# First weight chunk of a decoder kernel loaded in two transfers, with the residual's scaling moved in the order

## The chip, the cores and the metric

The kernel runs on the 8 cores of one Trainium2 chip. Two cores share a batch row of four; each computes both halves of its row through the retention layers and writes one half of the tokens. The cores don't talk to each other. The metric is device time in microseconds, of the slowest core.

## The reference, cut to what matters

```python
x = x + attn_stack(layernorm(x))        # two layers, below
x = x + smooth_quant_expert(layernorm(x), gate_up, down)
x = x + moe_ffn(layernorm(x))           # 2048 shared + 256 routed
...
for i in range(2):                      # attn_stack
    xn = layer_norm(x, g, b)
    q, k, v = xn @ Wq[i], xn @ Wk[i], xn @ Wv[i]      # 8 heads of 64
    y = group_norm(((q @ k.T) * decay_mask) @ v)
    ret = (silu(xn @ Wg[i]) * y) @ Wo[i] + x
    x = gelu(layer_norm(ret) @ W1[i] + b1[i]) @ W2[i] + b2[i] + ret
```

x is (4, 512, 512) in fp32. The inner stack normalises what is already normalised, so the kernel takes both normalisations of its first input in one pass.

## The kernel before

Every large product is done as three TensorE products of fp32r parts: each operand is split into a high part (a rounded copy) and a low part (the full value less the high part). Weights come from HBM in chunks of 1 MB into `rawA` (named raw_in in the profile), two buffers, and are split into `WA` (w_in); the output weights go the same way through `rawB` (raw_out) into `WB`. A chunk of the retention layers holds the q, k, v and g columns of two heads. Work is ordered by hand on every engine, by items: item 0 is chunk 0 on the first 256 tokens, item 1 is chunk 1 on the same tokens, and only then come the second 256 tokens of both.

The start is a chain of its own. SP issues x's first two blocks (`x_loaded0`, `x_loaded1`), chunk 0 (`raw_in0`), x's second half (`x_loaded2`), six small constants (`masks_loaded`), chunk 1 (`raw_in1`), and then the output weights, b2 and chunk 2. VectorE normalises the two blocks (`input_rows`), scales them into the residual (`input_resid`), and takes the low parts of chunk 0 behind ScalarE's high parts (`first_split_in` on both). TensorE turns the rows, runs dummy products (`warm_up`), and waits for the low parts and for the split of x (`ln_split`) before `kv_rows` of item 0.

Chunk 1 is split by three engines. GpSimd takes high and low part of its first 1024 columns (`split_in` on GpSimd: L1630 and L1659), ScalarE and VectorE the rest. On GpSimd this stands ahead of everything else in item 0:

```python
pool.wait_ge(s["ln_low"], KT // 2)
split_in(chunk_of(0, SPLIT_IN_AT[0]))       # chunk 1, behind raw_in1
input_pow(HT, range(HT))                    # L1644, behind VectorE's in_var_eps
...                                         # then v_low (L1672), kr_low (L1678) of item 0
```

On VectorE, item 0 has `v_decayed`, the low part of q, `input_var` of the second half (L1163, L1165, L1168) and the low part of k (`k_low`) in this order. TensorE's item 0 is k and v (`kv_rows`), q, the turn of k, four dummy products, `scores` (L394, waits for `k_low`), g, and `key_state` (L381, waits for `v_low` and `kr_low`).

Of the kernel before, what the change touches and what calls it, by code (L numbers as in the profile page):

```python
# [43 lines left out]
WSPLIT = 1024  # L44
# [8 lines left out]

SIGNALS = """
consts_loaded masks_loaded b2_loaded x_loaded0 x_loaded1 x_loaded2 x0_loaded qw_loaded qctx_loaded out_stored consts_set ident_copied
raw_in0 raw_in1 raw_out0 raw_out1
wa_hi_rest wa_lo_rest wa_hi_first wa_lo_first wb_hi wb_lo
norm_stats norm_aggr in_inverse norm_eps norm_pow in_scale ln_rows ln_turned ln_affine ln_high ln_low
a_kv a_kturned a_q a_g a_state a_diag a_values a_summed a_turned a_out
# [8 lines left out]
qr_row qr_copied q_out q_deq q_silu q_act q_turned2 q_first q_picked  # L68
x2_first x2_second x2_picked x2_added x2_added_pool m_rows m_turned m_hi m_low
m_gate m_up m_silu m_prod m_ghi m_glow m_out m_routed m_final  # L70
r_hi r_low r_logits r_copied r_top r_gap r_exp r_den r_rden r_w2 r_comb
""".split()


def decoder_kernel(nc, x, wa_attn, wb_attn, wa_ffn, wb_ffn, params, b2, consts, decay,
                   q_w, q_ctx, wa_mlp, wb_mlp, router, own_half, out):
    f32, f32r, bf16 = mybir.dt.float32, mybir.dt.float32r, mybir.dt.bfloat16
    ALU = mybir.AluOpType
    ACT = mybir.ActivationFunctionType
    AX = mybir.AxisListType  # L80

    with ExitStack() as ctx:
# [13 lines left out]
        WA = sb("w_in", [P, 2, 2, 2048], f32r)  # L96
        WB = sb("w_out", [P, 2, 2, 2048], f32r)
        rawA = sb("raw_in", [P, 2, 2048], f32)
# [164 lines left out]
        def _(sp):  # L263
            x_rows = x.rearrange("(t p) n -> p t n", p=P)

            def load_in(g):
                if g >= 2:
                    sp.wait_ge(s["wa_lo_rest"], g - 1)
                    sp.wait_ge(s["wa_lo_first"], g - 1)
                stage, c = divmod(g, CHUNKS)  # L270
                src = (wa_mlp[g - WEIGHT_CHUNKS] if g >= WEIGHT_CHUNKS else
                       (wa_ffn if stage % 2 else wa_attn)[stage // 2 * CHUNKS + c])
                sp.dma_start(rawA[:, g % 2, :], src).then_inc(s[f"raw_in{g % 2}"], 16)
# [8 lines left out]

            for t in range(HT):
                sp.dma_start(X[:, t, :], x_rows[:, t, :]).then_inc(s[f"x_loaded{t}"], 16)
            load_in(0)
            sp.dma_start(X[:, HT:TT, :], x_rows[:, HT:TT, :]).then_inc(s["x_loaded2"], 16)
            for dst, src in ((dec[:, :, :, :, :].rearrange("p a b c d -> p (a b c d)"), decay),
                             (ident2[:, :], consts[:, P:P + HEAD]), (mask[:, 0:HALF], consts[:, P + HEAD:P + HEAD + HALF]),
# [25 lines left out]
        def _(pe):  # L314
# [476 lines left out]
            def warm_up(o, n):  # L791

                for _ in range(n):
                    pe.matmul(o[:, :], warm[:, 0:P], warm[:, :], start=True, stop=True)  # L794
# [4 lines left out]
            for t in range(HT):  # L799
                pe.wait_ge(s["ln_rows"], t + 1)  # L800
                for k in range(KT):
                    at_ = k % 2 * HALF + t * P
                    mm = pe.transpose(bank[ATTN_LN_BANKS[k // 2]][:, at_:at_ + P], xn[:, t, k * P:(k + 1) * P], ident[:, :])
                    if k % 2 and t == HT - 1:
                        mm.then_inc(s["ln_turned"], 1)
            warm_up(bank[0], 18)
            for l in range(LAYERS):
                for i in range(NI):
                    attn_item(l, i)
# [22 lines left out]
        def _(act):  # L832
# [5 lines left out]

            def first_split_in():

                act.wait_ge(s["raw_in0"], 16)
                act.activation(WA[:, 0, 0, 0:WSPLIT], rawA[:, 0, 0:WSPLIT], ACT.Copy).then_inc(s["wa_hi_first"], 1)
                act.activation(WA[:, 0, 0, WSPLIT:2048], rawA[:, 0, WSPLIT:2048], ACT.Copy).then_inc(s["wa_hi_rest"], 1)

            def split_in(g):
# [228 lines left out]
        def _(dve):  # L1074
# [59 lines left out]
            def ln_split(stage, h, part=range(0, KT, 2)):  # L1134

                ln = 2 * stage + h
                for k in part:
                    dve.wait_ge(s["ln_affine"], KT * ln + k + 2)
                    dve.tensor_copy(XT[:, 0, k:k + 2, half_cols(h)], xtmp[:, k:k + 2, :]).then_inc(s["ln_high"], 1)
                    dve.wait_ge(s["ln_high"], KT // 2 * ln + k // 2 + 1)  # L1140
                    low(XT[:, 1, k:k + 2, half_cols(h)], xtmp[:, k:k + 2, :], XT[:, 0, k:k + 2, half_cols(h)]).then_inc(s["ln_low"], 1)

            def first_split_in():

                dve.wait_ge(s["wa_hi_first"], 1)
                low(WA[:, 0, 1, 0:WSPLIT], rawA[:, 0, 0:WSPLIT], WA[:, 0, 0, 0:WSPLIT]).then_inc(s["wa_lo_first"], 1)
                split_in(0)
# [23 lines left out]
            def input_rows(idx, src, part):  # L1171

                cols = slice(part[0], part[-1] + 1)
                dve.wait_ge(s["norm_pow"], idx + 1)
                dve.tensor_tensor(in_both[:, cols], in_rstd[:, 0, cols], in_rstd[:, 1, cols], ALU.mult).then_inc(s["in_scale"], 1)
                dve.wait_ge(s["in_scale"], idx + 1)
                for t in part:
                    ins = dve.tensor_scalar(xn[:, t, :], src[:, t, :], mv[:, t, 0:1], in_both[:, t:t + 1], ALU.subtract, ALU.mult)
                ins.then_inc(s["ln_rows"], 1)
# [372 lines left out]

            def combine():
                dve.wait_ge(s["r_exp"], 1)
                dve.tensor_scalar(rt[:, 2, :], rt[:, 1, :], 1.0, None, ALU.add).then_inc(s["r_den"], 1)
                dve.wait_ge(s["r_den"], 1)
                dve.reciprocal(rt[:, 3, :], rt[:, 2, :]).then_inc(s["r_rden"], 1)
                dve.wait_ge(s["r_rden"], 1)
                dve.tensor_tensor(rt[:, 4, :], rt[:, 1, :], rt[:, 3, :], ALU.mult).then_inc(s["r_w2"], 1)
                dve.wait_ge(s["r_w2"], 1)  # L1560
                dve.tensor_tensor(rt[:, 5, :], rt[:, 3, :], rt[:, 4, :], ALU.add).then_inc(s["r_comb"], 1)
                dve.wait_ge(s["r_comb"], 1)

            def mlp_item(j):
                if 1 <= j and j + 1 < MLP:
# [23 lines left out]
                input_var(t, (t,))  # L1589
            for t in range(HT):  # L1590
                input_rows(t, X, (t,))
            for t in range(HT):
                input_resid(t, X, (t,))
            first_split_in()
            ln_split(0, 0)
            dve.wait_ge(s["x_loaded2"], 16)
            input_stats(HT, resid(1), range(HT))
            for l in range(LAYERS):
# [225 lines left out]
```

## Time and profile before

| | us |
|---|---|
| median of 3 runs | 525.63 |
| lowest, highest | 525.57, 573.52 |
| the profiled execution | 525.25 |
| its span on the slowest core (core 4) | 523.5 |
| its span on the fastest core (core 2) | 521.6 |

The span runs from the first to the last instruction of a core; 1.75 us of the profiled time lie around it. All times below are from the start of the span. TensorE is busy for 95% of the span, VectorE for 69%, GpSimd for 46%, ScalarE for 40%.

### The profile page before, as it was taken

The page shows a single profiled execution, that of the slowest core. Times are in us where ns is not written, and L with a number is a line of the kernel's source. Part 1 is how long each engine was busy: PE and PEld are TensorE (multiplying, and loading weights), DVE is VectorE, ACT ScalarE, POOL GpSimd, SP SyncE. Part 2 cuts the span into 40 slices and gives each one's busy share as a digit, 9 for nine tenths or more (in the row PEclk, how much of TensorE's full clock was granted, in tenths as well). Part 3 has the DMA queues.
Part 4 walks back from the last instruction along what each step waited for, and adds up shares of the span by engine and source line. Part 5 has one row for each costly group of instructions (what it writes and reads, how often), then busy time and mean ns, then how long its engine had stood idle before and what let it go on. Part 6 is the DMA issues. An engine that isn't in the chain of part 4 may idle for free.

```text
span 523.5 us, 8806 instructions; the slowest of 8 cores (521.6 to 523.5 us)
## 1 busy us (share of the span) xinstructions
PE 498.4 (95%) x3511; PEld 439.1 (84%) x3514; DVE 363.4 (69%) x579; ACT 207.2 (40%) x395; POOL 240.8 (46%) x178
## 2 busy tenths in 40 slices
PE   7799999999999999999999899999999888999997
PEld 3688999888999988989999899899985545999986
DVE  5757766768666166767666786577487985699883
ACT  3245455473333133454544645143421541352320
POOL 1522753673453264226725732652553701574751
PEclk9999999999999999999999999999999999999999
DMA  8503202525223020013107284204023000063521
GB/s 219 211 1 101 102 1 64 179 83 158 84 82 100 21 80 1 1 41 99 65 0 241 78 274 153 100 4 159 1 82 120 1 1 1 1 233 130 185 98 40
DMA packets 10344, 47.07 MB, mean 90 GB/s; under 512 B 1728, under 2 KB 2112, under 8 KB 5952
## 3 DMA queue, kind: packets, MB, share of 16 engines
q1 hardware_dynamic: 10016, 46.42, 26.6%
q8 instruction: 28, 0.46, 0.3%
q10 hardware_dynamic: 288, 0.09, 0.1%
q14 instruction: 12, 0.10, 0.1%
HBM read 45.99 MB, written 0.52 MB: 89 GB/s over the span
## 4 chain that ended last, share of the span: by engine, by line
PE 72%; DVE 9%; POOL 7%; issue 7%; ACT 3%; DMA 1%; SPq 0%; POOLq 0%; ACTq 0%; DVEq 0%
PE bank L202 21%; PE bank L204 20%; PE bank L203 20%; PE bank L437 2%; PE bank L394 2%; POOL ffn_hidden L1630 1%; DMA resid<-x_rows_dram 1%; POOL w_in L1659 1%; PE bank L421 1%; POOL w_in L1650 1%; POOL y_rstd L1634 1%; PE bank L444 1%; PE bank L381 1%; PE bank L794 1%; POOL rstd L1639 1%
## 5 line engine op out<-in xcount | busy, mean ns | idle before, releaser
L202 PE MATMUL bank<-x_turned,w_in 128*128 128x256 f32 x528 | 152.1, 288 | 0.4 <-issue 0.4
L204 PE MATMUL bank<-x_turned,w_in 128*128 128x256 f32 x528 | 149.8, 284 | 0.0
L203 PE MATMUL bank<-x_turned,w_in 128*128 128x256 f32 x528 | 149.8, 284 | 0.0
L202 PEld LDWEIGHTS bank<-x_turned,w_in 128*128 128x128 f32 x528 | 101.5, 192 | 3.6 <-DVE w_in L1083 1.0
L203 PEld LDWEIGHTS bank<-x_turned,w_in 128*128 128x128 f32 x528 | 101.6, 192 | 0.7
L1630 POOL TENSOR_TENSOR ffn_hidden<-hidden,one 128x512 fp32r<-128x512 f32 x41 | 49.8, 1217 | 113.1 <-ACT hidden L969 77.4
L204 PEld LDWEIGHTS bank<-x_turned,w_in 128*128 128x128 f32 x528 | 101.6, 192 | 0.0
L1083 DVE TENSOR_TENSOR ffn_hidden<-hidden,ffn_hidden 128x512 fp32r<-128x512 f32 x41 | 55.5, 1362 | 47.7 <-POOL ffn_hidden L1630 47.7
L202 PE MATMUL bank<-w_out,ffn_hidden 128*128 128x512 f32 x164 | 64.8, 395 | 0.0
L203 PE MATMUL bank<-w_out,ffn_hidden 128*128 128x512 f32 x164 | 64.1, 391 | 0.0
L204 PE MATMUL bank<-w_out,ffn_hidden 128*128 128x512 f32 x164 | 63.9, 390 | 0.0
L1659 POOL TENSOR_TENSOR w_in<-raw_in,w_in 128x1024 fp32r<-128x1024 f32 x24 | 62.5, 2603 | 1.9
L969 ACT ACTIVATE hidden<-bank,params 128x256 f32<-128x256 f32 x64 | 30.2, 474 | 71.3 <-PE bank L204 71.2
L1630 POOL TENSOR_TENSOR w_in<-raw_in,one 128x1024 fp32r<-128x1024 f32 x24 | 45.9, 1912 | 11.8 <-DMA raw_in<-wa_attn_dram 8.6
L1083 DVE TENSOR_TENSOR w_in<-raw_in,w_in 128x1024 fp32r<-128x1024 f32 x24 | 45.0, 1880 | 1.1 <-ACT w_in L849 0.8
L855 ACT ACTIVATE w_out<-raw_out 128x1024 fp32r<-128x1024 f32 (+2 forms) x25 | 30.0, 1199 | 25.5 <-PE bank L204 25.5
L1083 DVE TENSOR_TENSOR w_out<-raw_out,w_out 128x1024 fp32r<-128x1024 f32 (+2 forms) x27 | 37.6, 1391 | 1.9 <-ACT w_out L855 1.8
L202 PE MATMUL bank<-w_in,x_turned 128*128 128x256 f32 x128 | 37.6, 293 | 1.0 <-DVE x_turned L1083 0.7
L204 PEld LDWEIGHTS bank<-w_out,ffn_hidden 128*128 128x128 f32 x164 | 30.8, 188 | 6.7
L203 PE MATMUL bank<-w_in,x_turned 128*128 128x256 f32 x128 | 36.1, 282 | 0.0
L204 PE MATMUL bank<-w_in,x_turned 128*128 128x256 f32 x128 | 36.1, 282 | 0.0
L202 PEld LDWEIGHTS bank<-w_out,ffn_hidden 128*128 128x128 f32 x164 | 30.9, 188 | 6.1 <-issue 0.4
(234 smaller groups left out, 915.7 us busy)
## 6 DMA issues: line engine op xcount, KB each, us to landing
raw_in<-wa_mlp_dram SPq DMA_DIRECT2D x9, 1024.0 KB, 7.6
raw_in<-wa_attn_dram SPq DMA_DIRECT2D x8, 1024.0 KB, 7.3
raw_in<-wa_ffn_dram SPq DMA_DIRECT2D x8, 1024.0 KB, 9.6
raw_out<-wb_ffn_dram SPq DMA_DIRECT2D x8, 1024.0 KB, 6.8
raw_out<-wb_mlp_dram SPq DMA_DIRECT2D x9, 512.0 KB, 4.9
raw_out<-wb_attn_dram SPq DMA_DIRECT2D x8, 256.0 KB, 3.9
quant_area_attn<-quant_w_dram SPq DMA_DIRECT2D x1, 1024.0 KB, 6.7
quant_area_attn<-x_rows_dram SPq DMA_DIRECT2D x1, 1024.0 KB, 11.9
```

The lines of the kernel that those rows point to most:

```text
L202: pe.matmul(out_, wh, vh, start=start, stop=False)
L203: pe.matmul(out_, wh, vl, start=False, stop=False)
L204: return pe.matmul(out_, wl, vh, start=False, stop=stop)
L381: mm = pe.matmul(bank[4][:, 0:4 * HEAD], kR[:, part, t, :], v, start=(t, part) == (0, 0), stop=(t, part) == (HT - 1, 1))
L394: mm = pe.matmul(bank[2 + r][:, j * HALF:HALF + j * P], kT[rows, n % 2, kp, keys], qT[rows, n % 2, qp, rest], start=(kp, qp) == (0, 0), st ...
L421: mm = pe.matmul(o[:, rest], vH[:, n % 2, t, r, :, :].rearrange("p s n -> p (s n)"), S_diag[:, r, 0, cols], start=t == 0 and h == 0, stop= ...
L437: mm = pe.matmul(bank[5][:, at_:at_ + HEAD], yT[:, r, t * P:(t + 1) * P], centre[:, :], start=True, stop=True)
L855: act.activation(WB[:, g % 2, 0, 0:n], rawB[:, g % 2, 0:n], ACT.Copy).then_inc(s["wb_hi"], 1)
L969: act.activation(hid[:, ft, :], bank[ft][:, 0:HALF], ACT.Gelu_apprx_tanh, bias=b1[:, l * CHUNKS + c, ft:ft + 1]).then_inc(s["f_gelu"], 1)
L1083: return dve.tensor_tensor(dst, full, f(hi), ALU.subtract)
L1630: return pool.tensor_tensor(hi, full, one[:, 0:1].to_broadcast([P, n]), ALU.mult)
L1659: pool.tensor_tensor(WA[:, g % 2, 1, 0:WSPLIT], rawA[:, g % 2, 0:WSPLIT], f(WA[:, g % 2, 0, 0:WSPLIT]), ALU.subtract).then_inc(s["wa_lo_fi ...
```

## The change

SP now issues chunk 0 as two transfers, columns 0 to 1023 (new semaphore `raw_first`) and 1024 to 2047 (`raw_in0`), waits for the first of the two to land, and goes on with x's second half only then. ScalarE takes the high part of the first columns behind `raw_first` alone. VectorE's two `input_resid` stand behind `first_split_in` and `ln_split`. Eighteen dummy products ahead of item 0 become twelve. Four semaphores of the router's weights become one with counts, which leaves VectorE's instructions there as they were.

```diff
             for t in range(HT):
                 sp.dma_start(X[:, t, :], x_rows[:, t, :]).then_inc(s[f"x_loaded{t}"], 16)
-            load_in(0)
+            sp.dma_start(rawA[:, 0, 0:WSPLIT], wa_attn[0][:, 0:WSPLIT]).then_inc(s["raw_first"], 16)
+            sp.dma_start(rawA[:, 0, WSPLIT:2048], wa_attn[0][:, WSPLIT:2048]).then_inc(s["raw_in0"], 16)
+            sp.wait_ge(s["raw_first"], 16)
             sp.dma_start(X[:, HT:TT, :], x_rows[:, HT:TT, :]).then_inc(s["x_loaded2"], 16)
...
-            warm_up(bank[0], 18)
+            warm_up(bank[0], 12)
...
+                act.wait_ge(s["raw_first"], 16)
+                act.activation(WA[:, 0, 0, 0:WSPLIT], rawA[:, 0, 0:WSPLIT], ACT.Copy).then_inc(s["wa_hi_first"], 1)
                 act.wait_ge(s["raw_in0"], 16)
-                act.activation(WA[:, 0, 0, 0:WSPLIT], rawA[:, 0, 0:WSPLIT], ACT.Copy).then_inc(s["wa_hi_first"], 1)
                 act.activation(WA[:, 0, 0, WSPLIT:2048], rawA[:, 0, WSPLIT:2048], ACT.Copy).then_inc(s["wa_hi_rest"], 1)
...
+            first_split_in()
+            ln_split(0, 0)
             for t in range(HT):
                 input_resid(t, X, (t,))
-            first_split_in()
-            ln_split(0, 0)
             dve.wait_ge(s["x_loaded2"], 16)
```

On SP's queue, the start of the program stood like this before (raw_in is a weight chunk, resid is x, the five names between are the small constants):

```order
L284 DMA resid<-x_rows_dram 128x512 x2
L273 DMA raw_in<-wa_attn_dram 128x2048
L286 DMA resid<-x_rows_dram 128x2x512
L291 DMA decays<-decays_dram 128x64
L291 DMA ident_stacked<-consts_dram 128x64
L291 DMA causal<-consts_dram 128x256
L291 DMA causal<-consts_dram 128x128
L291 DMA router_raw<-router_w_dram 128x32
L291 DMA own_half<-own_half_dram 128x2
L273 DMA raw_in<-wa_attn_dram 128x2048
```

And now, on the same queue at the same place (the wait for raw_first stands between the rows L286 and L288; a wait alone has no row):

```order
L284 DMA resid<-x_rows_dram 128x512 x2
L285 DMA raw_in<-wa_attn_dram 128x1024
L286 DMA raw_in<-wa_attn_dram 128x1024
L288 DMA resid<-x_rows_dram 128x2x512
L293 DMA decays<-decays_dram 128x64
L293 DMA ident_stacked<-consts_dram 128x64
L293 DMA causal<-consts_dram 128x256
L293 DMA causal<-consts_dram 128x128
L293 DMA router_raw<-router_w_dram 128x32
L293 DMA own_half<-own_half_dram 128x2
L273 DMA raw_in<-wa_attn_dram 128x2048
```

Nothing changes places; one row became two, and all behind it, chunk 1 in the last row among it, stands behind a wait.

On VectorE, between the normalised rows and the statistics of x's second half, it was:

```order
L1178 TENSOR_SCALAR x_rows<-resid,mean_var,in_both 128x512 [waits in_scale]
L1185 TENSOR_SCALAR resid<-resid,mean_var,in_rstd 128x512 [waits ln_rows] x2
L1083 TENSOR_TENSOR w_in<-raw_in,w_in 128x1024 [waits wa_hi_first]
L1083 TENSOR_TENSOR w_in<-raw_in,w_in 128x1024 [waits wa_hi_rest]
L1139 CAST x_turned<-x_affine 128x2x256 [waits ln_affine]
L1083 TENSOR_TENSOR x_turned<-x_affine,x_turned 128x2x256 [waits ln_high]
L1139 CAST x_turned<-x_affine 128x2x256 [waits ln_affine]
L1083 TENSOR_TENSOR x_turned<-x_affine,x_turned 128x2x256 [waits ln_high]
L1152 BN_STATS stats<-resid 128x6 [waits x_loaded2]
```

Now on VectorE, same place, with line numbers three higher:

```order
L1181 TENSOR_SCALAR x_rows<-resid,mean_var,in_both 128x512 [waits in_scale]
L1086 TENSOR_TENSOR w_in<-raw_in,w_in 128x1024 [waits wa_hi_first]
L1086 TENSOR_TENSOR w_in<-raw_in,w_in 128x1024 [waits wa_hi_rest]
L1142 CAST x_turned<-x_affine 128x2x256 [waits ln_affine]
L1086 TENSOR_TENSOR x_turned<-x_affine,x_turned 128x2x256 [waits ln_high]
L1142 CAST x_turned<-x_affine 128x2x256 [waits ln_affine]
L1086 TENSOR_TENSOR x_turned<-x_affine,x_turned 128x2x256 [waits ln_high]
L1188 TENSOR_SCALAR resid<-resid,mean_var,in_rstd 128x512 [waits ln_rows] x2
L1155 BN_STATS stats<-resid 128x6 [waits x_loaded2]
```

The two scalings of the residual went from ahead of the split to behind it.

## Rows read from the trace of the kernel before

**Rows 1.** All cores: span and mean granted TensorE clock, cores 2 and 4.

```profile
core 2: 521.6 us, clock 1.000
...
core 4: 523.5 us, clock 0.996
```

**Rows 2.** Timeline of SP's queue, core 4: start, duration, instruction.

```profile
1.64 0.43 SPq L273 DMA_DIRECT2D raw_in<-wa_attn_dram  x1
2.12 0.43 SPq L286 DMA_DIRECT2D resid<-x_rows_dram  x1
...
6.84 0.71 SPq L273 DMA_DIRECT2D raw_in<-wa_attn_dram  x1
```

**Rows 3.** DMA issues at 1.2, 6.8, 58.4 and 86.8 us: size, us to landing.

```profile
resid<-x_rows_dram SPq DMA_DIRECT2D x1, 256.0 KB, 5.7
...
raw_in<-wa_attn_dram SPq DMA_DIRECT2D x1, 1024.0 KB, 10.9
...
raw_in<-wa_ffn_dram SPq DMA_DIRECT2D x1, 1024.0 KB, 5.9
...
raw_out<-wb_ffn_dram SPq DMA_DIRECT2D x1, 1024.0 KB, 7.7
```

**Rows 4.** Timeline, core 4, 9 to 16 us: start, duration, instruction, [idle before].

```profile
9.94 1.00 DVE L1185 TENSOR_SCALAR resid<-resid,mean_var,in_rstd 128x512 f32<-128x512 f32 x2
10.01 1.06 ACT L842 ACTIVATE w_in<-raw_in 128x1024 fp32r<-128x1024 f32 x1 [6.85 <-DMA raw_in<-wa_attn_dram]
...
10.57 4.05 PE L794 MATMUL bank<-warm 128*128 128x512 bf16 x18
10.97 1.04 ACT L843 ACTIVATE w_in<-raw_in 128x1024 fp32r<-128x1024 f32 x1
11.10 2.36 DVE L1083 TENSOR_TENSOR w_in<-raw_in,w_in 128x1024 fp32r<-128x1024 f32 x2 [0.16 <-ACT w_in L842]
...
13.38 0.42 DVE L1139 CAST x_turned<-x_affine 128x512 fp32r<-128x512 f32 x1
...
14.67 0.36 PE L202 MATMUL bank<-w_in,x_turned 128*128 128x256 f32 x1
...
15.50 1.28 DVE L1152 BATCH_NORM_STATS2 stats<-resid 128x6 f32<-128x512 f32 x2
```

**Rows 5.** Timeline, core 4, 17 to 28 us.

```profile
17.85 1.89 POOL L1630 TENSOR_TENSOR w_in<-raw_in,one 128x1024 fp32r<-128x1024 f32 x1 [8.60 <-DMA raw_in<-wa_attn_dram]
...
18.63 0.42 DVE L1245 TENSOR_TENSOR v_decayed_rows<-bank,decays 128x256 f32<-128x256 f32 x1 [1.56 <-issue]
...
19.82 2.35 POOL L1659 TENSOR_TENSOR w_in<-raw_in,w_in 128x1024 fp32r<-128x1024 f32 x1
...
20.35 1.85 DVE L1163 TENSOR_SCALAR in_var_eps<-mean_var 128x2 f32<-128x2 f32 x1
...
23.25 0.91 PE L394 MATMUL bank<-attn_work 64*128 64x256 f32 x12 [2.62 <-DVE attn_work L1083]
...
24.78 0.73 POOL L1678 TENSOR_TENSOR attn_work<-k_rows,attn_work 128x256 fp32r<-128x256 f32 x1
...
26.82 0.94 PE L381 MATMUL bank<-attn_work 128*128 128x256 f32 x4
```

**Rows 6.** Timeline, core 5, 22 to 26 us.

```profile
22.19 0.16 DVE L1163 TENSOR_SCALAR in_var_eps<-mean_var 128x2 f32<-128x2 f32 x1
...
23.98 1.53 POOL L1672 TENSOR_TENSOR attn_work<-v_decayed_rows,attn_work 128x256 fp32r<-128x256 f32 x1
```

**Rows 7.** Timeline, core 2, 17 to 26 us.

```profile
17.36 1.89 POOL L1630 TENSOR_TENSOR w_in<-raw_in,one 128x1024 fp32r<-128x1024 f32 x1 [9.47 <-DMA raw_in<-wa_attn_dram]
...
25.19 0.71 PE L381 MATMUL bank<-attn_work 128*128 128x256 f32 x4
```

**Rows 8.** Stretches, core 4: busy by engine, granted clock, DMA share, GB/s.

```profile
24.00:25.00 1.00, 1.00 (x8) 0.93 (x6) 1.00 (x3) 0.00 (x0) 1.00 (x2) 0.54 0.06 16
...
28.00:29.00 1.00, 1.00 (x10) 1.00 (x10) 0.95 (x4) 0.00 (x0) 0.00 (x0) 1.00 0.00 0
```

More of the change, by code:

```diff
@@ L55 @@
 consts_loaded masks_loaded b2_loaded x_loaded0 x_loaded1 x_loaded2 x0_loaded qw_loaded qctx_loaded out_stored consts_set ident_copied
-raw_in0 raw_in1 raw_out0 raw_out1
+raw_first raw_in0 raw_in1 raw_out0 raw_out1
 wa_hi_rest wa_lo_rest wa_hi_first wa_lo_first wb_hi wb_lo
@@ L70 @@
 m_gate m_up m_silu m_prod m_ghi m_glow m_out m_routed m_final
-r_hi r_low r_logits r_copied r_top r_gap r_exp r_den r_rden r_w2 r_comb
+r_hi r_low r_logits r_copied r_top r_gap r_exp r_weights
 """.split()
@@ L1554, in combine @@
                 dve.wait_ge(s["r_exp"], 1)
[L1555 to L1562, printed above, removed]
+                dve.tensor_scalar(rt[:, 2, :], rt[:, 1, :], 1.0, None, ALU.add).then_inc(s["r_weights"], 1)
+                dve.wait_ge(s["r_weights"], 1)
+                dve.reciprocal(rt[:, 3, :], rt[:, 2, :]).then_inc(s["r_weights"], 1)
+                dve.wait_ge(s["r_weights"], 2)
+                dve.tensor_tensor(rt[:, 4, :], rt[:, 1, :], rt[:, 3, :], ALU.mult).then_inc(s["r_weights"], 1)
+                dve.wait_ge(s["r_weights"], 3)
+                dve.tensor_tensor(rt[:, 5, :], rt[:, 3, :], rt[:, 4, :], ALU.add).then_inc(s["r_weights"], 1)
+                dve.wait_ge(s["r_weights"], 4)
             def mlp_item(j):
```

## The prediction, made before the run

> **What bounds the kernel now.** TensorE is busy for 95% of the span, so whatever the change gains or loses in the first 27 us is carried to the end about one for one, as long as it moves the moment from which TensorE runs without a gap. I looked for that moment in four views. The spans of all cores come first [rows 1]: the slowest core has 523.5 us, the fastest 521.6, and the one with the longer span has the lower mean clock. Then the timeline up to the first real product. There the reader sees a plain chain: chunk 0 lands, ScalarE makes the high part of its first columns from 10.01 to 11.07, VectorE takes both low parts from 11.10 to 13.46, casts x at 13.38 and splits it, and TensorE starts `kv_rows` at 14.67, right behind its dummy products [rows 4]. VectorE's two scalings of the residual (1.00 us) end just before the chain reaches it, so they too set its start on this core.
>
> The third view is the timeline from 17 to 28 us, and it says that 14.67 is not the moment that counts [rows 5]. GpSimd starts to split chunk 1 when that chunk lands, at 17.85. It has nothing else to wait for. VectorE's `input_var`, an operation on two numbers per partition, starts at 20.35 and takes 1.85 us: it ends at 22.20, with GpSimd's second operation, which runs from 19.82 to 22.17. On core 5 the same instruction came when GpSimd was done, and took 0.16 us [rows 6]. So VectorE stands still for as long as GpSimd's operation lasts. `k_low` is queued behind it, TensorE's `scores` wait for `k_low`, sit idle for 2.62 us and start at 23.25 [rows 5]. GpSimd's own `kr_low`, the last that `key_state` needs from it, ends at 25.51, 7.66 us after chunk 1 landed. `key_state` starts at 26.82 on core 4, and at 25.19 on core 2, where chunk 1 was in use from 17.36 [rows 5, 7]. That is 8.97 and 7.83 us behind the landing. The difference of about 1.1 is the clock: on core 4 TensorE was granted about half of it (0.54, the 1.2 GHz level) from 24 us on, after the idle time ahead of `scores`, and all of it (the 2.4 GHz level) again by 28 [rows 8]. **The start is therefore bound by the landing of chunk 1**, by way of GpSimd, and 7.8 to 9.0 us follow it.
>
> **The change part by part.** *The start of `kv_rows`.* The first half of chunk 0 should land at T1, between x's second block (issued at 1.17 and 5.7 us to landing, so 6.9 [rows 3]) and the whole chunk (10.0 [rows 4]). Half of that way is 8.4; I take 8.2. The second half lands no later than the whole did, 10.0. ScalarE then makes the first high part from 8.2 to 9.3 and the second from 10.0 to 11.0 (1.04 [rows 4]). VectorE, without the scalings, is free at about 10.05, takes the first low part to 11.2 and the second to 12.4 (2.36 for both [rows 4]). The cast that began at 13.38 begins at about 12.4, and `kv_rows` at 13.6 or 13.7: **1.0 us earlier**. Twelve dummy products instead of eighteen end at 10.57 + 4.05 x 12/18 = 13.3 and no longer stand in the way. The scalings, now behind the split, fill 1.0 us that the earlier split leaves ahead of the statistics at 15.50; those start as before, and cost nothing until `v_decayed`, which comes at 18.63 after an idle 1.56 us [rows 4, 5]. If that cover were gone, up to 1.0 us would show there.
>
> *The wait on SP.* Behind it stand x's second half, six constants, chunk 1, two output chunks, b2 and chunk 2. x's second half was issued at 2.12 and chunk 1 at 6.84: 4.72 us for seven issues [rows 2]. If they cost the same behind T1, chunk 1 is issued at 8.2 + 4.7 = 12.9. Some of those issues may have been slow because the queue was full; at the 0.43 us of the second [rows 2] seven take 3.0, and chunk 1 is issued at 11.2. I take the middle, **12.1, which is 5.3 us later than now**.
>
> *The landing of chunk 1.* It takes less time from its issue than the 10.9 us of now, since less is queued ahead of it. The nearest rows are a 1 MB chunk alone, 5.9 us, and one with another 1 MB chunk issued right behind it, 7.7 us [rows 3]. Here 1 MB of smaller transfers and then chunk 2 follow it, and a rest of x's second half is ahead of it; I take 7.0. It lands at 12.1 + 7.0 = **19.1**, against 17.85 (17.36 on core 2): 1.25 us later. The bounds are 11.2 + 5.9 = 17.1 and 12.9 + 7.7 = 20.6, so from 0.75 earlier to 2.75 later.
>
> The Trainium skill (DMA: Bandwidth & Descriptors, section Anatomy of one DMA) gives a fitted cost of about 2.0 us plus the bytes at 436 GB/s, measured on another issuing path. An estimate by that page is 4.4 us for 1 MB, and chunk 1 would land at 16.5, ahead of where it lands now. No row here shows 1 MB in so short a time.
>
> *What follows the landing.* VectorE reaches `input_var` about 1.0 earlier, at 19.35. With chunk 1 at 19.1 it meets GpSimd's first operation (1.89 us) and waits to 21.0. Its second small operation then meets GpSimd's second one (2.35 us) and waits to about 23.4. `k_low` follows, and `scores` start at about 24.2, which is 5.1 behind the landing where 5.4 is the figure now [rows 5]. So the 1.0 us gained ahead of `kv_rows` ends in a longer wait, and the time follows chunk 1. The sum is 1.25 later, less up to 0.3, plus up to 0.5 where VectorE and GpSimd meet once more. I take **1.3 us**.
>
> *The rest.* The router's semaphores change no instruction and cost nothing. The constants, issued between 8.7 and 12.5, must be there when `v_decayed` wants them, at about 17.6; the last small one needs at most the 5.7 us of x's block from its issue [rows 3], so 18.2 at worst, and 0.6 us would show only if chunk 1 didn't bind anyway. x's second half is wanted at 15.5 and issued at 8.3; the same 5.7 us plus one more block's worth leave it in time.
>
> The profiled execution took 525.25, of which the span is 523.5. With 1.3 us more it is 526.55; the median of the runs is 0.38 above that execution, which makes **526.9**.
>
> **The rivals.** *Faster: chunk 1 lands in time.* If the issues behind T1 are quick and nothing much is ahead, it lands at 17.1 to 17.5, and the start is 0.3 to 0.7 us earlier. The other way to the same end is that VectorE passes `input_var` ahead of GpSimd (landing at 20.1 or so) and GpSimd's chain of 7 us is then short enough: on core 4 `key_state` might come at 26.5 and with no halved clock save another 1.1. Against it stands the 4.7 us of issues; for it, that nothing competes with chunk 0 now. It gives about 524.8. By the page's figure for a transfer above this one would be the outcome, and the rows so far don't bear it out.
>
> *Slower: TensorE waits for `key_state` and pays at half clock.* If chunk 1 lands behind 20.1, `scores` are done early (at about 20.5), g by 22, and TensorE then sits idle until GpSimd's `kr_low`, at 20.6 + 7.1 = 27.7. VectorE's low part of chunk 1, which now comes after that whole chain, would meet GpSimd's split: on core 5 such a meeting stretched GpSimd's 0.73 us operation to 1.53 [rows 5, 6]. A stretch of 1.2 us puts `key_state` at 28.9, 2.1 later than now, and the idle 5 us bring half clock behind it, in place of the one now paid ahead of it, for another 1 us. That is 528.7. It decides from a landing of about 20.1 on. The Trainium skill (SBUF — State Buffer, section Who interferes with whom) says that an operation of VectorE with two inputs in SBUF holds off one of GpSimd that reads SBUF, and that whichever began first keeps the ports. By that rule the stretch comes in this case for certain; on core 5 the trace agrees, with the 1.53 us.
>
> *The change doesn't do what it says.* The two halves may travel side by side, so that T1 is near 10 and not 8.2. The gain ahead of `kv_rows` shrinks to 0.5, everything behind SP's wait moves another 1.8 us, and the result is that of the rival above, some 528.5. Against it: x's first block, whose successor was already queued, came well ahead of the second.
>
> **How the numbers follow.** The forecast has 0.57, and its own range is 525.7 to 528.2 (landing 0.1 to 2.4 later, with 0.2 us between runs). Faster by a little has 0.23, the idle and half clock 0.12, halves that land together 0.06. About 0.02 remain for what none of them covers. The range takes in most of the two main rivals: 524.4 to 529.0. A measurement of this kernel can tell about 2% from no change, which is 10.5 us; the whole start is under 27 us, and no case above comes near that. So: faster by over 2% 0.01, within 2% 0.97, slower by over 2% 0.02.
>
> **What the profile after would show.** `kv_rows` near 13.6. SP's issue of chunk 1 between 11.2 and 12.9. GpSimd's first split between 17.1 and 20.6, likely near 19.1. `input_var` or the small operation behind it stretched to the end of a GpSimd operation. `scores` about 5 us, `key_state` 7.5 to 9 us behind the landing. The prediction is wrong if chunk 1 lands as early as now, if `key_state` does not follow the landing, or if TensorE makes up the time later in a stretch that I took as full.

## The result, and the profile after

The changed kernel takes 529.56 us, the median of 4 runs (529.42 to 530.24). The kernel before, run beside it, took 525.57 us (median of 3, 525.42 to 525.63). The ratio is 1.008, with an interval of 1.0067 to 1.0094: the change costs 4.0 us. Some executions of these kernels and of those below, at 538 us and more, are disturbed and are left out of all medians and comparisons here.

That is within 2%, to which 0.97 had been given. The direction was forecast, the size was not: 526.9 was expected, with a range up to 529.0, and the time lies above it. What happened has the pieces of the rival called "TensorE waits for `key_state` and pays at half clock", which had 0.12, and a larger size.

In the kernel after, most lines stand 2 or 3 higher than before. The profiled execution took 530.24 us. First the spans of all cores, two shown; the others lie between 525.2 and 525.9 us:

```profile
core 0: 528.4 us, clock 0.990
...
core 4: 526.9 us, clock 0.994
```

Every core is longer than it was, and the slowest is now core 0. That one is read below. It is an extreme: the median of the cores went from 522.8 to 525.9 us, 3.1 more, and the slowest from 523.5 to 528.4, 4.9 more. Its SP queue shows x's second half, the first issue behind the wait, and chunk 1:

```profile
9.34 0.38 SPq L288 DMA_DIRECT2D resid<-x_rows_dram  x1
...
12.65 0.43 SPq L273 DMA_DIRECT2D raw_in<-wa_attn_dram  x1
```

The wait ended at about 9.3, and chunk 1 was issued 3.3 us later, at 12.65, where it was issued at 6.84 before [rows 2]. On all eight cores it is 12.28 to 12.76. Its way to landing on core 0, among the DMA issues at 12 to 13 us (size, us to landing):

```profile
raw_in<-wa_attn_dram SPq DMA_DIRECT2D x1, 1024.0 KB, 9.6
```

On the other cores the same transfer takes 7.7 to 9.2 us. The timeline of core 0 from 9 to 15 us answers to [rows 4]:

```profile
9.35 1.06 ACT L844 ACTIVATE w_in<-raw_in 128x1024 fp32r<-128x1024 f32 x1 [6.20 <-DMA raw_in<-wa_attn_dram]
9.59 2.75 PE L796 MATMUL bank<-warm 128*128 128x512 bf16 x12
...
10.44 2.46 DVE L1086 TENSOR_TENSOR w_in<-raw_in,w_in 128x1024 fp32r<-128x1024 f32 x2 [1.39 <-ACT w_in L844]
10.59 1.06 ACT L846 ACTIVATE w_in<-raw_in 128x1024 fp32r<-128x1024 f32 x1 [0.18 <-DMA raw_in<-wa_attn_dram]
...
14.11 0.36 PE L202 MATMUL bank<-w_in,x_turned 128*128 128x256 f32 x1 [1.76 <-DVE x_turned L1086]
```

The front of the chain did what it was meant to: the first half is in use at 9.35, the second at 10.59, and `kv_rows` starts at 14.11 instead of 14.67 on core 4 before. Over the cores it starts at 13.74 to 14.17, which is 0.5 to 1.5 us earlier than on the same cores before. The next timeline, 21 to 45 us on core 0, answers to [rows 5] and shows where that went:

```profile
21.28 0.16 DVE L1166 TENSOR_SCALAR in_var_eps<-mean_var 128x2 f32<-128x2 f32 x1
...
22.43 1.90 POOL L1633 TENSOR_TENSOR w_in<-raw_in,one 128x1024 fp32r<-128x1024 f32 x1 [14.16 <-DMA raw_in<-wa_attn_dram]
22.48 0.91 PE L396 MATMUL bank<-attn_work 64*128 64x256 f32 x12 [0.92 <-DVE attn_work L1086]
...
23.41 2.00 DVE L1086 TENSOR_TENSOR w_in<-raw_in,w_in 128x1024 fp32r<-128x1024 f32 x1 [1.07 <-ACT w_in L852]
...
24.41 3.20 POOL L1662 TENSOR_TENSOR w_in<-raw_in,w_in 128x1024 fp32r<-128x1024 f32 x1
...
29.22 0.72 POOL L1681 TENSOR_TENSOR attn_work<-k_rows,attn_work 128x256 fp32r<-128x256 f32 x1
...
30.09 1.20 PE L383 MATMUL bank<-attn_work 128*128 128x256 f32 x4 [5.07 <-POOL attn_work L1681]
...
44.56 0.44 PE L446 MATMUL bank<-ident,y_rows 128*128 128x128 f32 x2 [1.02 <-DVE y_rows L1202]
```

GpSimd stands for 14.16 us until chunk 1 lands, and splits it from 22.43. `input_var` has already passed and takes its 0.16 us; `scores` no longer wait for it. But GpSimd's second operation is stretched to 3.20 us (2.35 before), and TensorE waits 5.07 us for `kr_low`. `key_state` starts at 30.09, against 25.81 on this core before. On all cores it follows the landing by 7.65 to 7.8 us: 27.83 to 30.09.

The last row shown, `turn_back` of item 0, is a landmark for what is lost by then. On core 4, whose row of before is

```profile
39.76 0.44 PE L444 MATMUL bank<-ident,y_rows 128*128 128x128 f32 x2 [1.15 <-DVE y_rows L1199]
```

it comes at 43.17 after, 3.4 us later, and the span of that core went from 523.5 to 526.9, which is 3.4 too. From `turn_back` to the end both take 483.7 us. So **the whole loss lies ahead of 45 us**, and nothing of it is given back. For the slowest cores of the two traces (4 before, 0 after) the span grew by 4.9 us: 3.27 of it is the later `key_state` (30.09 less 26.82), and 1.53 is a longer way from there to `turn_back` (14.47 against 12.94). The stretches of core 0 show the reason for that second part (us, busy time of PE, PEld, DVE, ACT, POOL, granted clock, DMA share, GB/s):

```profile
10.00:12.00 2.00, 2.00 (x11) 0.88 (x9) 1.55 (x2) 1.82 (x3) 0.00 (x0) 1.00 0.21 57
...
14.00:16.00 2.00, 1.77 (x12) 1.63 (x13) 1.97 (x5) 0.00 (x0) 0.00 (x0) 0.92 0.60 92
16.00:18.00 2.00, 2.00 (x11) 2.00 (x11) 1.39 (x4) 0.00 (x0) 0.00 (x0) 0.50 0.82 176
...
30.00:32.00 2.00, 1.91 (x9) 1.94 (x10) 0.63 (x3) 0.00 (x0) 0.00 (x0) 0.50 0.00 0
...
34.00:36.00 2.00, 2.00 (x12) 2.00 (x11) 1.93 (x6) 0.00 (x0) 0.14 (x1) 0.50 0.00 0
36.00:38.00 2.00, 2.00 (x18) 2.00 (x18) 0.86 (x2) 0.57 (x2) 0.00 (x0) 0.96 0.02 4
```

Behind its idle time TensorE has the lower level (0.50, 1.2 GHz) until 36 us and issues 9 to 12 matmuls in 2 us where it issues 18 at the full one. All cores show such a stretch somewhere between 25 and 36 us; before, it came once on six of eight, between 24 and 29 on five of them and between 16 and 20 on core 5. The early one at 16 to 18 us is on cores 0, 1 and 6 only, behind the idle 1.76 us ahead of `kv_rows`; it puts `scores` at 22.5 to 23.5 there instead of 20.7 to 21.1, and TensorE waits for GpSimd all the same.

The last two columns tell of the queue. In 10 to 12 us it moved 57 GB/s on this core (134 to 277 on the others) and in 14 to 16 us 92 (140 to 241). In the same stretches the cores before moved 256 to 315 and 262 to 301; core 4:

```profile
10.00:12.00 2.00, 1.92 (x11) 1.17 (x12) 1.84 (x4) 1.99 (x3) 0.00 (x0) 1.00 1.03 298
...
14.00:16.00 2.00, 1.84 (x11) 1.17 (x10) 1.97 (x4) 0.00 (x0) 0.00 (x0) 1.00 0.97 297
```

### The profile page after: what moved, and what is told of

It reads as the page before. It is cut to its first block, busy times and chain, and to the rows that moved or that the text cites. A ratio compares the mean times of both kernels' runs of the same rounds, so it can differ in the third digit from the quotient of the medians.

```text
span 528.4 us, 8795 instructions; the slowest of 8 cores (525.2 to 528.4 us)
## 1 busy us (share of the span) xinstructions
PE 498.9 (94%) x3505; PEld 441.0 (83%) x3508; DVE 364.5 (69%) x579; ACT 207.8 (39%) x395; POOL 241.6 (46%) x178
## 4 chain that ended last, share of the span: by engine, by line
PE 70%; POOL 9%; DVE 7%; issue 7%; DMA 3%; ACT 3%; SPq 1%; POOLq 0%; ACTq 0%; DVEq 0%
PE bank L202 21%; PE bank L204 20%; PE bank L203 20%; DMA raw_in<-wa_attn_dram 3%; PE bank L439 2%; PE bank L396 2%; POOL w_in L1662 2%; POOL ffn_hidden L1633 1%; POOL w_in L1633 1%; PE bank L423 1%; POOL w_in L1653 1%; POOL y_rstd L1637 1%; PE bank L383 1%; PE bank L446 1%; ACT x_affine L868 1%
## 5 line engine op out<-in xcount | busy, mean ns | idle before, releaser
L202 PE MATMUL bank<-w_in,x_turned 128*128 128x256 f32 x128 | 39.3, 307 | 2.7 <-DVE x_turned L1086 2.5
L203 PE MATMUL bank<-w_in,x_turned 128*128 128x256 f32 x128 | 37.9, 296 | 0.0
L204 PE MATMUL bank<-w_in,x_turned 128*128 128x256 f32 x128 | 37.8, 295 | 0.0
```

The lines of the kernel that those rows point to most:

```text
L202: pe.matmul(out_, wh, vh, start=start, stop=False)
L203: pe.matmul(out_, wh, vl, start=False, stop=False)
L204: return pe.matmul(out_, wl, vh, start=False, stop=stop)
```

## The experiments

Three theories were set against each other. A: the time follows the landing of chunk 1, which SP's wait puts off. B: the halves, the moved scaling or the fewer dummy products do it, through the clock. C: the constants behind the wait come too late. The kernels of one group ran beside the kernel before on one chip. Line numbers in their rows differ by one to five.

**The wait taken out (e1).** The kernel after without one line:

```diff
-            sp.wait_ge(s["raw_first"], 16)
```

> The changed kernel without SP's wait: two transfers, the moved scaling and twelve dummy products stay. Theory A (the time follows the landing of chunk 1, which the wait put off): chunk 1 is issued near 7 us and lands near 17.5, the whole loss of 4.0 us goes, and the earlier start of the first products shows or not: 524.5 to 525.8. Theory B (the loss is in the two smaller transfers, the moved scaling or the fewer dummy products, by way of the clock): 528 to 530, as in the changed kernel. Theory C (the constants land too late for the decayed v): as A, since the constants are early again.

Measured: 525.66 us, ratio 1.0000 (0.9988 to 1.0012). Core 4, SP's issue of chunk 1, GpSimd's split, `key_state`:

```profile
8.22 0.64 SPq L273 DMA_DIRECT2D raw_in<-wa_attn_dram  x1
...
17.43 1.89 POOL L1632 TENSOR_TENSOR w_in<-raw_in,one 128x1024 fp32r<-128x1024 f32 x1 [9.57 <-DMA raw_in<-wa_attn_dram]
...
27.06 0.71 PE L382 MATMUL bank<-attn_work 128*128 128x256 f32 x4 [0.42 <-POOL attn_work L1680]
```

The whole loss is gone with that line, and chunk 1 lands as before (16.8 to 17.95 over the cores). The other parts of the change together cost nothing that can be measured. This speaks against B.

**The wait put in (e2).** The kernel before, with only the two transfers and the wait; scaling, 18 dummy products and the moment at which ScalarE starts stay as before:

```diff
-            load_in(0)
+            sp.dma_start(rawA[:, 0, 0:WSPLIT], wa_attn[0][:, 0:WSPLIT]).then_inc(s["raw_first"], 16)
+            sp.dma_start(rawA[:, 0, WSPLIT:2048], wa_attn[0][:, WSPLIT:2048]).then_inc(s["raw_in0"], 16)
+            sp.wait_ge(s["raw_first"], 16)
...
+                act.wait_ge(s["raw_first"], 16)
                 act.wait_ge(s["raw_in0"], 16)
```

> The kernel before with chunk 0 in two transfers and SP's wait for the first of them; scaling, dummy products and ScalarE's waits as before. Theory A: chunk 1 is issued at 12.5 and lands between 20 and 22, and the whole loss is here: 528.5 to 530.5. Theory B: no loss, 525 to 526. Theory C: as A.

Measured: 528.54 us, ratio 1.0050 (1.0032 to 1.0069). The slowest core, 4, with `turn_back` of item 0 as the last row:

```profile
12.88 0.43 SPq L273 DMA_DIRECT2D raw_in<-wa_attn_dram  x1
...
22.52 1.89 POOL L1633 TENSOR_TENSOR w_in<-raw_in,one 128x1024 fp32r<-128x1024 f32 x1 [14.88 <-DMA raw_in<-wa_attn_dram]
...
30.17 1.19 PE L383 MATMUL bank<-attn_work 128*128 128x256 f32 x4 [5.26 <-POOL attn_work L1681]
...
44.05 0.44 PE L446 MATMUL bank<-ident,y_rows 128*128 128x128 f32 x2 [1.01 <-DVE y_rows L1202]
```

The same rows as on core 0 after, within 0.3 us up to `key_state` and 0.5 earlier at `turn_back`. The wait alone makes most of the loss: 3.0 us against its neighbours, where the full change lost 4.0. The intervals of the two touch, so whether the rest is real stays open.

**The scaling alone (e9).** The kernel before with the residual's scaling behind the split:

```diff
-            for t in range(HT):
-                input_resid(t, X, (t,))
             first_split_in()
             ln_split(0, 0)
+            for t in range(HT):
+                input_resid(t, X, (t,))
```

> The kernel before with only the residual's scaling moved behind the split of x. Theory A (the time follows the landing of chunk 1, which is not touched): 525 to 526. Theory B (the move itself costs or gains, since it shifts VectorE's work against GpSimd's): a difference of 1 us or more either way.

Measured: 525.28 us, ratio 0.9996 (0.9987 to 1.0005). No difference that can be measured, in either direction.

**Chunk 1 ahead of x's second half (e3).** The kernel after without the wait, chunk 1 issued right behind chunk 0:

```diff
-            sp.wait_ge(s["raw_first"], 16)
+            load_in(1)
             sp.dma_start(X[:, HT:TT, :], x_rows[:, HT:TT, :]).then_inc(s["x_loaded2"], 16)
...
-            load_in(1)
             load_out(0)
```

> The changed kernel without SP's wait and with chunk 1 issued right behind chunk 0, ahead of x's second half and the constants. Theory A: chunk 1 lands near 14, GpSimd begins to split at 15 when the split of x is done, VectorE finds it done at 19.3, scores start near 20.5 and key_state near 23: 3 us less than before, 522 to 523.5. Theory B: 528 to 530. Theory C: the constants land last, at 16 to 19, so the decayed v waits and the gain is lost: 525 to 529.

Measured: 524.25 us, ratio 0.9975 (0.9966 to 0.9984): faster than before by 1.3 us, less than expected. GpSimd and `key_state` on core 4:

```profile
15.27 2.13 POOL L1632 TENSOR_TENSOR w_in<-raw_in,one 128x1024 fp32r<-128x1024 f32 x1 [6.65 <-DVE x_turned L1085]
17.48 2.45 POOL L1661 TENSOR_TENSOR w_in<-raw_in,w_in 128x1024 fp32r<-128x1024 f32 x1
...
24.28 0.71 PE L382 MATMUL bank<-attn_work 128*128 128x256 f32 x4 [0.59 <-POOL attn_work L1680]
```

The releaser of GpSimd's split is no longer the DMA but VectorE's split of x, and landing earlier than that gives nothing. Three cores are held by more than that: 1, 3 and 5 had the half clock between 14 and 20 us, and their `key_state` came at 25.30 to 25.96, where the other five have 24.28 to 24.66. The slowest core, 3 (522.5), is one of them.

**Chunk 1 later, without touching chunk 0 (e4).** The kernel before with one wait, for x's second half, ahead of chunk 1 and of nothing before it:

```diff
+            sp.wait_ge(s["x_loaded2"], 16)
             load_in(1)
```

> The kernel before with one more wait: SP holds chunk 1, and what stands behind it, until x's second half has landed (about 12 us); the constants are issued as before, and chunk 0 stays one transfer. Theory A: chunk 1 is issued at 12 and lands at 19.5 to 21: 527.5 to 530. Theory B: 525 to 526. Theory C: 525 to 526, since the constants are not touched.

Measured: 526.79 us, ratio 1.0023 (1.0013 to 1.0034), under what was expected. Core 1, the slowest:

```profile
12.26 0.33 SPq L273 DMA_DIRECT2D raw_in<-wa_attn_dram  x1
...
20.13 1.89 POOL L1631 TENSOR_TENSOR w_in<-raw_in,one 128x1024 fp32r<-128x1024 f32 x1 [10.37 <-DMA raw_in<-wa_attn_dram]
...
27.93 0.71 PE L382 MATMUL bank<-attn_work 128*128 128x256 f32 x4 [2.31 <-POOL attn_work L1679]
```

Chunk 1 is issued nearly as late as after (11.3 to 12.3), but takes 5.0 to 7.7 us to landing (median of the cores 6.3) and not 7.7 to 9.6: x's half has landed by then. On this core it is in use at 20.13, and the time is between before and after. The issue alone does not set the time; the landing does. The constants are issued as before here, so this loss is not theirs, which speaks against C.

**A shorter wait (e11).** The kernel after, but SP waits for x's second block, which lands before chunk 0's first half:

```diff
-            sp.wait_ge(s["raw_first"], 16)
+            sp.wait_ge(s["x_loaded1"], 16)
```

> The changed kernel, but SP waits for x's second block (5 to 7 us) and not for the first half of chunk 0 (9 us). Theory A: chunk 1 is issued about 3 us earlier, near 9 to 10, and lands near 18 to 19.5; key_state follows at 25.8 to 27.2: 526 to 527.5, between the kernel before and the changed one. If it is the wait as such and not its length: 529 or more.

Measured: 526.67 us, ratio 1.0027 (1.0014 to 1.0041), a third of the loss. The trace is of the fastest of these runs, 525.27 us, which lost nothing. In it chunk 1 is issued at 8.4 to 10.6, some 2.5 us later than before, but takes 7.1 to 8.7 us to landing and not 10.3 to 11.0. So it is in use at 16.3 to 17.9, no later than before (17.2 to 17.9), and `key_state` starts at 24.5 to 26.9 (25.2 to 26.8 before). A later issue with the same landing costs nothing there, as A has it. That chunk 1 landed later in the runs that did lose is not shown.

**Chunk 1 as the first thing behind the wait (e6).** The kernel after, wait kept:

```diff
             sp.wait_ge(s["raw_first"], 16)
+            load_in(1)
             sp.dma_start(X[:, HT:TT, :], x_rows[:, HT:TT, :]).then_inc(s["x_loaded2"], 16)
...
-            load_in(1)
             load_out(0)
```

> The changed kernel with chunk 1 issued right behind SP's wait, ahead of x's second half and the constants. Theory A: what counts is when chunk 1 lands, not that SP waits: chunk 1 is issued near 9.5 and lands at 15.5 to 17, and the time is that of the kernel before or less, 524 to 526. Theory C (late constants): they are issued up to 13.5 and land behind chunk 1 at 17 to 20, and the decayed v waits for them: 526 to 529. Theory B: 529 to 530.

Measured: 525.85 us, ratio 1.0006 (0.9995 to 1.0017), so no loss although SP waits as long. But the gain that chunk 1's early landing allows doesn't come. Core 3, the slowest, with chunk 1's way to landing first (among the DMA issues at 9.2 to 9.3 us):

```profile
raw_in<-wa_attn_dram SPq DMA_DIRECT2D x1, 1024.0 KB, 7.0
...
16.38 1.89 POOL L1633 TENSOR_TENSOR w_in<-raw_in,one 128x1024 fp32r<-128x1024 f32 x1 [7.70 <-DMA raw_in<-wa_attn_dram]
...
21.48 0.42 DVE L1248 TENSOR_TENSOR v_decayed_rows<-bank,decays 128x256 f32<-128x256 f32 x1 [1.24 <-DMA own_half<-own_half_dram]
...
28.40 0.64 PE L383 MATMUL bank<-attn_work 128*128 128x256 f32 x4
```

Chunk 1 is in use at 16.38, and now VectorE's `v_decayed` waits for the last constant, `own_half`, until 21.48. Over the cores chunk 1 takes 5.7 to 7.0 us to landing, with a median of 6.35. C's mechanism acts here, where chunk 1 goes first. In the kernel after the last constant landed at 15.2 to 16.3 us and `v_decayed` started at 17.74 or later, so the constants were in time.

**x's second half ahead of the wait (e12).** It fills the queue while SP waits:

```diff
-            sp.wait_ge(s["raw_first"], 16)
             sp.dma_start(X[:, HT:TT, :], x_rows[:, HT:TT, :]).then_inc(s["x_loaded2"], 16)
+            sp.wait_ge(s["raw_first"], 16)
```

> The changed kernel with x's second half issued ahead of SP's wait; the constants and chunk 1 stay behind it, so chunk 1 is issued at nearly the same time, near 12. The changed kernel's chunk 1 took 7.8 to 9.8 us from its issue, where 7.0 was forecast. Theory A1 (the 512 KB of x issued just ahead of it held it up): it now takes 5.5 to 7.5, lands at 17.5 to 19.5, and the time is 526 to 527.5. Theory A2 (what is issued behind it, output weights, b2 and chunk 2, shares the transfer engines with it): it still takes 7.8 to 9.8, lands at 20 to 22, and the time is 528.5 to 530.

Measured: 528.88 us, ratio 1.0053 (1.0034 to 1.0072). Core 1, the slowest:

```profile
13.45 0.43 SPq L273 DMA_DIRECT2D raw_in<-wa_attn_dram  x1
...
22.52 1.89 POOL L1633 TENSOR_TENSOR w_in<-raw_in,one 128x1024 fp32r<-128x1024 f32 x1 [13.32 <-DMA raw_in<-wa_attn_dram]
...
30.33 0.81 PE L383 MATMUL bank<-attn_work 128*128 128x256 f32 x4 [2.31 <-POOL attn_work L1681]
```

Neither side held cleanly. With x beside it chunk 0's first half lands later (in use at 9.66 to 10.71, not 8.98 to 9.46), so the wait ends later, and chunk 1 is issued at 12.4 to 13.45. Its transfer is shorter: 6.5 to 8.9 us to landing, with a median of 7.2 over the cores, where the kernel after has 8.05. So the rest of x's half, which is no longer ahead of it, was worth about 0.9 us of that transfer by these medians, though the cores' values overlap and there is one trace of each; the later issue takes most of it back.

**GpSimd takes chunk 1 later (e5).** In the kernel after, GpSimd's split of chunk 1 is moved behind its `v_low` and `kr_low`, so that `key_state` no longer has the landing ahead of it:

```diff
                     pool.tensor_tensor(kR[:, 1, :, :], krow[:, n % 2, :, :], f(kR[:, 0, :, :]), ALU.subtract).then_inc(s["kr_low"], 1)
+                if n == 0:
+                    split_in(chunk_of(0, SPLIT_IN_AT[0]))
...
-            split_in(chunk_of(0, SPLIT_IN_AT[0]))
```

> The changed kernel with GpSimd's split of chunk 1 moved behind the low parts of v and k of item 0; SP's wait stays. Theory A says that chunk 1 counts by way of GpSimd's order: key_state then no longer waits for chunk 1 and starts near 24, though chunk 1 still lands at 20 to 22.5, and the next wait is item 1's k and v for the split itself, near 27: 526 to 528. If the delay came by another way (item 1's own need of chunk 1, or ScalarE's wait for it ahead of the gate), the time stays at 529 to 530.

Measured: 529.05 us, ratio 1.0065 (1.0053 to 1.0077); 526 to 528 was expected, and that missed. Core 0, `key_state` and then `kv_rows` of item 1:

```profile
22.79 1.89 POOL L1633 TENSOR_TENSOR w_in<-raw_in,one 128x1024 fp32r<-128x1024 f32 x1
23.14 0.64 PE L383 MATMUL bank<-attn_work 128*128 128x256 f32 x4
...
28.06 0.55 PE L202 MATMUL bank<-w_in,x_turned 128*128 128x256 f32 x1 [4.28 <-issue]
```

`key_state` starts at 23.14, free of the landing. The next item, which multiplies by chunk 1 itself, waits instead: TensorE is idle for 4.28 us ahead of 28.06. The way past GpSimd's order only moved the wait. What bounds the start now is not told apart: GpSimd begins the split 0.85 us (core 0) to 3.6 us after chunk 1 has landed, since its own low parts go first. On the slowest core, 2 (527.5), chunk 1 landed at 21.55 and the split began at 25.11, behind a stretch at half clock from 14 to 20 us.

**The clock (e7, e10, e8, e14).** e7 and e10 are the kernel after with 18 dummy products in place of 12; e8 is e3 with 18:

```diff
-            warm_up(bank[0], 12)
+            warm_up(bank[0], 18)
```

> The changed kernel with eighteen dummy products, as before. Theory A: the clock that falls in the first products on some cores is hidden behind the wait for chunk 1, so nothing changes: 529 to 530. Theory B: 526 to 528.5, since those cores keep full clock.

> The changed kernel with eighteen dummy products, the same as the run before that gave no comparison. If the fewer dummies are a part of the loss by way of half clock in the first products: 528.2 to 529.0, between the kernel with the wait alone (528.6) and the changed one. If the clock there is hidden behind the wait for chunk 1: 529.3 to 530.

> Chunk 1 right behind chunk 0, no wait on SP, and eighteen dummy products. With chunk 1 no longer in the way, the first products count: the cores that fell to half clock there (three of eight with twelve dummies, 0.7 to 1.7 us longer) keep full clock, and the slowest core comes down to the others: 523 to 524. If the dummies do not decide the clock, 524 to 525.

e7 has only two times, 528.89 and 529.58 us, and no ratio. e10 took 529.05 us, ratio 1.0063 (1.0043 to 1.0082). The early stretch at half clock is gone in its trace on seven cores; on core 7, where the rows of x were turned late, it falls on the dummy products and `kv_rows` starts only at 16.63. The time can't be told from that of the kernel after. e8 took 524.05 us, ratio 0.9974 (0.9963 to 0.9985): **it beats both kernels**, by 1.4 and about 5.5 us, though it can't be told from e3. Two of its cores, the others being 520.8 to 521.3:

```profile
core 0: 521.0 us, clock 1.000
...
core 7: 521.5 us, clock 1.000
```

With 0.6 us of idle time ahead of `key_state` all cores keep the full clock, and their spans lie within 0.7 us. e14 asks for the price of the clock alone: the kernel after with 18 dummy products at the start and 18 more ahead of `key_state` of item 0, in the idle time there:

```diff
+                    if n == 0:
+                        warm_up(bank[6], 18)
                     key_state(n)
```

> The changed kernel with eighteen dummy products ahead of item 0 and eighteen more ahead of item 0's key_state, where TensorE sits idle for 2 to 6 us in the changed kernel. Chunk 1 still lands at 20 to 22.5 and key_state still follows it by 7.7 us. If half clock behind that idle time is a part of the loss (about 1 us by the forecast's rival, more by the longer stretches of it in the changed kernel's trace): 527.5 to 528.5. If the loss is the late key_state alone: 529 to 530.

Measured: 528.73 us, ratio 1.0069 (1.0054 to 1.0084). By the runs it is 0.8 us below the kernel after, with intervals that overlap. The dummy products have a price of their own: on cores 1 and 7, where chunk 1 was in use at 18.50 and 17.64, `key_state` starts right behind them, at 29.16 and 26.69. The rows of cores where they end in time separate the two better. Core 0 of e14 (span 524.5):

```profile
20.20 1.90 POOL L1635 TENSOR_TENSOR w_in<-raw_in,one 128x1024 fp32r<-128x1024 f32 x1 [12.18 <-DMA raw_in<-wa_attn_dram]
...
27.86 0.71 PE L383 MATMUL bank<-attn_work 128*128 128x256 f32 x4 [0.82 <-POOL attn_work L1683]
...
40.58 0.44 PE L446 MATMUL bank<-ident,y_rows 128*128 128x128 f32 x2 [1.15 <-DVE y_rows L1204]
```

and core 3 of the kernel after (span 525.9), which got chunk 1 at the same time:

```profile
20.19 1.89 POOL L1633 TENSOR_TENSOR w_in<-raw_in,one 128x1024 fp32r<-128x1024 f32 x1 [12.21 <-DMA raw_in<-wa_attn_dram]
...
27.84 1.20 PE L383 MATMUL bank<-attn_work 128*128 128x256 f32 x4 [4.56 <-POOL attn_work L1681]
...
41.99 0.44 PE L446 MATMUL bank<-ident,y_rows 128*128 128x128 f32 x2 [1.02 <-DVE y_rows L1202]
```

The same landing, the same start of `key_state`, and 12.72 against 14.15 us from there to `turn_back`. On these cores the clock costs 1.4 us, and the spans differ by 1.4.

## Why the prediction was wrong, point by point

**What bounds the kernel.** Right. The start is bound by the landing of chunk 1, through GpSimd. e1 and e2 show it from both sides, and in e3 and e4, which move the landing by other means, the time goes the same way. e5 gives no further support: it trades this wait for one behind GpSimd's new order.

**The start of `kv_rows`, 13.6, 1.0 earlier.** Near: 13.74 to 14.17, 0.5 to 1.5 earlier. Its first term was off. T1 was set at 8.2 and came at 9.0 to 9.5: the halves arrive 1.2 us apart on core 0, and the first is 0.55 to 1.6 ahead of where the whole chunk was on the same core. The prediction's opening also says that the two scalings set the start of this chain; in [rows 4] they end at 10.94 and VectorE then waits 0.16 us for ScalarE, so on that core they did not. And the forecast had no idle time ahead of `kv_rows`: TensorE is idle there for 1.05 to 2.38 us, with the half clock behind it on three cores. e1 bears out that this start is worth nothing while chunk 1 is the later one.

**The issue of chunk 1, 12.1.** Measured 12.3 to 12.8, inside the bounds. Two errors partly cancel: T1 was 1.1 later, and the seven issues took 3.3 us and not 3.9, near the price of a queue with room.

**The landing of chunk 1, 19.1.** This is **the step that failed**: the term of 7.0 us from issue to landing. It took 7.7 to 9.6 us, with a median of 8.05 over the cores, and chunk 1 was in use at 20.18 to 22.43. On core 0, the slowest, it was in use 3.3 us later than forecast; 2.6 of that are this term and 0.55 the later issue. Five cores lie inside the bound of 20.6; cores 0, 4 and 5 are above it, with the slowest among them. The forecast had one landing for all cores, but the metric follows the last: the landings lay within 0.6 us of each other before and within 2.25 after.

The upper bound had been taken from a chunk with only another chunk behind it, and that less is queued ahead of chunk 1 than before was counted as an advantage. Two things ahead of it stood against that. x's second half, also held back by the wait, was still moving: it landed on core 0 at 9.34 + 4.6, 1.3 us after chunk 1's issue (DMA issues at 9 to 10 us):

```profile
resid<-x_rows_dram SPq DMA_DIRECT2D x1, 512.0 KB, 4.6
```

And the constants, issued just ahead of chunk 1, landed 2.8 to 3.6 us after its issue. In 14 to 16 us core 0 moved 92 GB/s, and 197 of the 265 packets of that stretch are under 512 bytes, pieces of the constants, which the kernel before sent earlier. e6 sizes the two together: behind the same wait, but with chunk 1 ahead of both, it took 6.35 us in the median, 1.7 less, though what follows chunk 1 differs there as well. e12, which moves x's half alone, puts about 0.9 us of that on x's half; the rest is left to the constants by subtraction, and was not tried by itself. That the wait lets the queue run low does not explain the longer transfer: e6 waits as long, and in e4 the cores moved only 5 to 139 GB/s in 12 to 14 us, with chunk 1 just issued, and it landed in 5.0 to 7.7. Nor does what is issued behind chunk 1: that is the same in e4, in e12 and in the kernel after. Why cores 0 and 4 got chunk 1 last stays open.

The Trainium skill (DMA: Bandwidth & Descriptors, section Anatomy of one DMA) would give 4.4 us for 1 MB, by the estimate worked out ahead of the run. The trace doesn't agree: 7.7 us at the least after, and 5.0 at the least in e4.

**What follows the landing.** The forecast had VectorE's `input_var` wait for GpSimd, as before, and `scores` 5 us behind the landing. This step missed too: on six of eight cores `input_var` went ahead (0.16 us) and `scores` came before the split was far. That is the condition which the second rival named, a landing from about 20.1 on. Its pieces came as it said: TensorE waits up to 6.15 us for `kr_low`, GpSimd's split is held off by VectorE's low part of the same chunk (on those six cores), and a stretch at half clock follows. Its sizes were 28.9 for `key_state` (27.8 to 30.1 measured), 1.2 us for the stretch of GpSimd (0.85), and 1 us for the clock (1.4 to 1.5, by e14 and the slowest core). It gave 528.7. The profiled execution took 530.24, with chunk 1 at 22.43 on the slowest core and not at 20.6.

The rows of core 0 show that stretch in detail. VectorE asks at 23.41, during GpSimd's first operation, and takes 2.00 us for what takes 1.18 by itself [rows 4]. It ends at 25.41, and GpSimd's second operation, begun at 24.41, ends 2.20 us behind that. The Trainium skill (SBUF — State Buffer, section Who interferes with whom) says that such a VectorE operation and one of GpSimd keep each other off; here the trace agrees.

**The rest.** The scaling costs nothing (e9), as forecast. The constants were priced at nothing unless chunk 1 didn't bind; e6 shows that case. That they would lengthen chunk 1's own transfer was not in the sum.

Whether the 1 us between e2 and the full change comes from the fewer dummy products or is chance can't be told from these runs: e2, e10 and e14 overlap it.

## What to carry to other kernels

A wait on the engine that issues the loads puts off every load queued behind it and lets the queue run low meanwhile. So price the load that is needed next, not only the one that is hurried. A transfer's time is read from what shares the queue with it, above all from what the same wait has put just ahead of it; when the rows at hand only show it among large transfers, the bound upward has to be set wider. Where the metric is that of the slowest core, a landing needs its spread over the cores and not one value. Where a start is bound by the second chunk, hurry that one: issued right behind the first, it gave 1.3 us here, until the next dependency (the split of x, and in e6 the constants) took over.

## What the hardware showed that was not expected

- The loads ran at 249 to 375 GB/s per core while the queue was full (kernel before, core 4, stretches of 2 us from 6 to 18 us). A stretch with mostly packets under 512 bytes moved 92 GB/s with the DMA engines 60% busy (kernel after, core 0, 14 to 16 us).
- 1 MB took from 5.0 us (e4) to 11.5 us (e3) to land, by what was queued around it.
- Idle time of 1.70 to 6.15 us ahead of `key_state` was followed by the lower clock on all eight cores. Ahead of `kv_rows` it was followed by it on cores 0, 1 and 6 (idle for 1.73 to 2.16 us) but not on cores 4 and 7 (2.38 and 2.20 us). With the idle time filled by dummy products (e14) seven cores show 0.999 or 1.000 over the whole span.
- Two streams of operations of VectorE and GpSimd on the same chunk stretched each other in turn: 1.18 to 2.00 us on the one, 2.35 to 3.20 us on the other.
